# A hybrid model's forward pass: unrolled experts in alternation, and feed-forward weights folded by butterflies

**Profile.** One profiled execution on the slowest core, in us unless ns is written; L12 is line 12 of the kernel. 1 busy time (PEld: TensorE's weight loads), 2 busy tenths in 40 slices (PEclk: granted clock), 3 DMA queues, 4 the chain that ended last, 5 costly groups with the idle time before them and its releaser, 6 DMA issues. The chain is left out here.

```text
span 4199.9 us, 60170 instructions
## 1 busy us (share of the span) xinstructions
PE 3325.2 (79%) x20508; PEld 2123.8 (51%) x20508; DVE 2177.5 (52%) x4985; ACT 1691.8 (40%) x3538; POOL 1273.0 (30%) x1468
## 2 busy tenths in 40 slices
PE   5888889789969898989987989998255389994452
PEld 2344435368844444537873444455145357764342
DVE  2766667332256676753226766674722344547321
ACT  1444546423325555663323555565011155541110
POOL 5324241122222222123231221214177200003573
PEclk9899999989979999999997999998577599995676
DMA  4222122100033223200003322313277300003676
GB/s 125 53 58 53 40 62 47 45 1 0 0 73 71 46 66 66 45 14 0 0 13 74 76 58 51 75 34 101 81 158 152 107 1 1 1 17 122 146 157 177
DMA packets 249288, 258.77 MB, mean 62 GB/s; under 512 B 34768, under 2 KB 224336, under 8 KB 248656
## 3 DMA queue, kind: packets, MB, share of 16 engines
q1 hardware_dynamic: 223024, 215.45, 20.4%
q0 software_dynamic: 24576, 37.77, 5.1%
q10 hardware_dynamic: 1440, 2.36, 0.4%
HBM read 167.44 MB, written 86.84 MB: 61 GB/s over the span
## 5 line engine op out<-in xcount | busy, mean ns | idle before, releaser
L681 DVE TENSOR_REDUCE attn_m<-attn_ps_a 128x1 f32<-128x512 f32 (+3 forms) x1920 | 1108.7, 628 | 348.3 <-PE attn_ps_a L523 201.1
L611 ACT ACTIVATE attn_probs<-attn_ps_s 128x512 f32<-128x512 f32 (+2 forms) x1920 | 941.6, 562 | 402.6 <-PE attn_ps_s L455 322.8
L455 PE MATMUL attn_ps_s<-attn_qs,attn_ks 99*128 99x512 bf16 (+3 forms) x2304 | 696.2, 333 | 129.1 <-ACT attn_probs L611 68.9
L523 PE MATMUL attn_ps_a<-attn_ks,attn_qs 96*128 96x512 bf16 (+3 forms) x2304 | 728.6, 337 | 19.8 <-DVE attn_m L681 11.3
L414 POOL TENSOR_SCALAR_AFFINE_SELECT attn_probs<-attn_probs 128x512 f32<-128x512 f32 x384 | 247.2, 649 | 1067.0 <-ACT attn_probs L611 1063.4
L473 PE MATMUL attn_ps_o<-attn_probs,attn_v_aug 128*32 128x512 f32 (+3 forms) x4608 | 457.6, 516 | 4.4 <-POOL attn_probs L414 4.4
L455 PEld LDWEIGHTS attn_ps_s<-attn_qs,attn_ks 99*128 99x128 bf16 x2304 | 209.2, 98 | 481.9 <-ACT attn_probs L611 185.7
L526 PE MATMUL attn_ps_a<-causal_q,ident_b 128*128 128x128 bf16 x1536 | 316.8, 225 | 0.0
L523 PEld LDWEIGHTS attn_ps_a<-attn_ks,attn_qs 96*128 96x128 bf16 x2304 | 227.6, 99 | 151.5 <-DVE attn_m L681 56.2
L884 POOL TENSOR_TENSOR mlp_mid_lo<-mlp_whole,mlp_mid_hi 128x512 fp32r<-128x512 f32 x128 | 164.1, 1287 | 393.5 <-ACT mlp_mid_hi L901 393.5
L473 PEld LDWEIGHTS attn_ps_o<-attn_probs,attn_v_aug 128*32 128x32 f32 x4608 | 123.3, 112 | 247.6 <-issue 201.6
(11 more groups left out here) (279 smaller groups left out, 6163.0 us busy)
## 6 DMA issues: line engine op xcount, KB each, us to landing
stacks<-attn_cq SPq DMA_DIRECT2D x96, 384.0 KB, 2.4
attn_qs<-stacks SPq DMA_DIRECT2D x576, 64.0 KB, 3.5
attn_ks<-stacks SPq DMA_DIRECT2D x270, 128.0 KB, 4.1
moe1e_w_gu<-in_gate_up SPq DMA_DIRECT2D x64, 192.0 KB, 3.3
moe2e_w_gu<-in_gate_up SPq DMA_DIRECT2D x64, 192.0 KB, 3.3
moe_rows<-moe_rows SPq DMA_DIRECT2D x16, 640.0 KB, 4.3
moe_sums<-moe_zeros SPq DMA_DIRECT2D x2, 4224.0 KB, 17.1
moe_sums<-x_res SPq DMA_DIRECT2D x2, 4096.0 KB, 14.2
```

Of the source, the lines that this page charges most:

```text
L455: mm = nc.tensor.matmul(bank[:, w * i:w * i + w], ks[r][0:KALL, h, 128 * kt:128 * kt + 128], qs[r][0:KALL, c, h, q0 - 512 * c:q0 - 512 * c ...
L523: mm = nc.tensor.matmul(bank[:, w * i:w * i + w], qs[r][0:KSUM, qt // 4, h, 128 * (qt % 4):128 * (qt % 4) + 128], ks[r][0:KSUM, h, k0:k0 + w],
L611: nc.scalar.activation(to, of, ACT.Exp, scale=DH ** -0.5).then_inc(p_ready, 1)
L681: nc.vector.tensor_reduce(to, of, AX.X, ALU.max, negate=False).then_inc(mine(u), 1)
```

**Old kernel.**

- time, median of 3: 4194.89 us (4189.03 to 4196.52)
- profiled execution: time, span: 4201.58 us, 4199.9 us
- busy over the span: TensorE, VectorE, ScalarE, GpSimd: 79%, 52%, 40%, 30%
- stretch 3930 to 4200 us (second expert layer, store): TensorE, GpSimd busy: 118.56, 166.08 of 270 us
- the same stretch: granted TensorE clock, DMA share: 0.68, 0.71
- issue to landing of a transfer, median: gather, scatter: 2.9 us, 4.7 us
- issue to landing: raw down weights, raw up and gate weights: 12.0 us, 8.4 us

**Task.**

```python
def _L0_ffn_ref(...):                       # HIDDEN 256, INTER 1024
    x = fwht(x * SU_ug) / SCALE             # Walsh-Hadamard over 256
    x_up = x @ W_up.T * (Wscale_ug[:INTER] * SCALE)
    x_gate = x @ W_gate.T * (Wscale_ug[INTER:] * SCALE)
    x = jax.nn.silu(x_gate) * x_up
    x = fwht(x * SU_dp) / SCALE             # Walsh-Hadamard over 1024
    return x @ W_down.T * (Wscale_dp * SCALE)

def _L1_ffn_ref(...):                       # E 64 experts, TOP_K 8, CAPACITY C 128
...
    xe = jnp.zeros((E, C, H)).at[flat_e, pos].set(x_rep, mode='drop')
    gu = jnp.einsum('ech,ehf->ecf', xe, gate_up_proj)
    g, u = jnp.split(gu, 2, axis=-1)
    ye = jnp.einsum('eci,eih->ech', jax.nn.silu(g) * u, down_proj)
    y_flat = jnp.where(valid[:, None], ye[flat_e, jnp.minimum(pos, C - 1)], 0.0)
    y = jnp.sum(y_flat.reshape(-1, K, H) * topw.reshape(-1, K)[..., None], axis=1)
```

**Change tried.** The fold of the feed-forward weights does the part of the Hadamard transform that runs across the 128-row pieces as sums and differences on VectorE: three stages of two instructions over half of the down weights each, and for each 512 columns of the up and gate weights one sum and one difference. TensorE then does one product for each 512 columns, 12 in all instead of 160 of 256 or 512 columns. The large loads stay on the sync queue, the down weights first, the small ones go to the scalar queue, and each step waits for its own data.

The experts are written out without a loop. GpSimd alternates one gather with one scatter, that of the expert five before; the multiplications that carried waits and the copies of slot and weight columns are gone. VectorE does an expert's product and its weighting one step apart instead of four and five experts behind. The sums come back in four pieces of eight tiles, each added as it lands.

```diff
...
-        raw_dn = sb("raw_dn", [P, KI, D], F32)
+        sum_ug = sb("sum_ug", [P, KD, 2 * INTER], F32)
+        raw_dn = [sb(f"raw_dn{i}", [P, KI, D], F32) for i in range(2)]
...
-        ps = [pb(f"ps{i}", [P, 512], F32) for i in range(2)]
...
+        ps = [pb(f"ps{i}", [P, 512], F32) for i in range(4)]
+        dn_in, ug_in, had_in, scales_in = sem("dn_in"), sem("ug_in"), sem("had_in"), sem("scales_in")
+        dve, dn_ready, ug_ready = sem("dve"), sem("dn_ready"), sem("ug_ready")
+        folded, scaled = sem("folded"), sem("scaled")
         block = start()
...
+        STAGES = 3
+        jobs = [(w_dn[:, 2 * n:2 * n + 2, :].rearrange("p c n -> p (c n)"), [(c, D) for c in (2 * n, 2 * n + 1)]) for n in range(KI // 2)] + \
+               [(w_ug[:, a1, 512 * c:512 * c + 512], (a1, c)) for c in range(QU) for a1 in range(KD)]
         @block.sync
         def _(sp):
...
+            sp.dma_start(raw_dn[0][:], wdn_dram.rearrange("(k p) n -> p k n", p=P)).then_inc(dn_in, 16)
+            sp.dma_start(raw_ug[:], wug_dram.rearrange("(k p) n -> p k n", p=P)).then_inc(ug_in, 16)
+        @block.scalar
+        def _(act):
+            nc.scalar.dma_start(had[:], had_dram.rearrange("m p n -> p m n")).then_inc(had_in, 16)
+            nc.scalar.dma_start(su_d[:], su_dp).then_inc(scales_in, 16)
+            nc.scalar.dma_start(sc_d[:], scale_dp.partition_broadcast(P)).then_inc(scales_in, 16)
+            nc.scalar.dma_start(su_u[:], su_dram).then_inc(scales_in, 16)
+            nc.scalar.dma_start(sc_u[:], scale_ug.partition_broadcast(P)).then_inc(scales_in, 16)
         @block.tensor
         def _(pe):
...
+            pe.wait_ge(had_in, START + 16)
+            for n, (dst, of) in enumerate(jobs):
+                if n < KI // 2:
+                    pe.wait_ge(dn_ready, START + 2)
+                else:
+                    pe.wait_ge(ug_ready, START + 2 * (of[1] + 1))
+                if n >= 4:
+                    pe.wait_ge(scaled, START + n - 3)
+                if n < KI // 2:
+                    moving = raw_dn[STAGES % 2][:, 2 * n:2 * n + 2, :].rearrange("p c n -> p (c n)")
+                    nc.tensor.matmul(ps[n % 4][:], had[:, 2, :], moving, start=True, stop=True).then_inc(folded, 1)
+                else:
+                    a1, c = of
+                    nc.tensor.matmul(ps[n % 4][:], had[:, 0, :], sum_ug[:, a1, 512 * c:512 * c + 512], start=True, stop=True).then_inc(folded, 1)
         @block.vector
         def _(v):
...
+            step = Steps(v, dve)
+            step.begin(0)
+            def scale(n):
+                dst, of = jobs[n]
                 v.wait_ge(folded, START + n + 1)
...
+                if n < KI // 2:
+                    for i, (c, w) in enumerate(of):
+                        ins = nc.vector.scalar_tensor_tensor(w_dn[:, c, :], ps[n % 4][:, w * i:w * i + w], su_d[:, c:c + 1], sc_d[:], ALU.mult, ALU.mult)
+                else:
+                    a1, c = of
+                    ins = nc.vector.scalar_tensor_tensor(dst, ps[n % 4][:], su_u[:, a1:a1 + 1], sc_u[:, 512 * c:512 * c + 512], ALU.mult, ALU.mult)
+                ins.then_inc(scaled, 1)
+            v.wait_ge(dn_in, START + 16)
+            for stage in range(STAGES):
+                span = 1 << stage
+                lower, upper = (raw_dn[stage % 2][:].rearrange("p (g two s) n -> p g two (s n)", two=2, s=span)[:, :, i, :] for i in range(2))
+                plus, minus = (raw_dn[(stage + 1) % 2][:].rearrange("p (g two s) n -> p g two (s n)", two=2, s=span)[:, :, i, :] for i in range(2))
+                for to, op in ((plus, ALU.add), (minus, ALU.subtract)):
+                    ins = nc.vector.tensor_tensor(to, lower, upper, op)
+                    if stage == STAGES - 1:
+                        ins.then_inc(dn_ready, 1)
+                    else:
+                        step.done(ins)
+                if stage < STAGES - 1:
+                    step.wait()
+            v.wait_ge(ug_in, START + 16)
+            for c in range(QU):
+                at = slice(512 * c, 512 * c + 512)
+                nc.vector.tensor_tensor(sum_ug[:, 0, at], raw_ug[:, 0, at], raw_ug[:, 1, at], ALU.add).then_inc(ug_ready, 1)
+                nc.vector.tensor_tensor(sum_ug[:, 1, at], raw_ug[:, 0, at], raw_ug[:, 1, at], ALU.subtract).then_inc(ug_ready, 1)
+                if c == 0:
+                    v.wait_ge(scales_in, START + 64)
+                scale(c)
+            for n in range(KI // 2, len(jobs)):
+                scale(n)
             v.wait_ge(scaled, START + len(jobs))
...
-    STEP, G, R = 16, 4, 8
+    R, LAG = 8, 5
     ROW = D + E
+    BACK = 4
+    BT = NT // BACK
...
+        def wait_gathered(engine, e):
+            engine.wait_ge(gathered[e % R], 16 * (e // R + 1))
+        def wait_added(engine, e):
+            engine.wait_ge(added[e % 2], 16 * (e // 2 + 1))
         @block.sync
         def _(sp):
-            def step(i, e, m):
-                j = m % R
-                sp.wait_ge(y_psum, count(e - R + 1))
-                sp.dma_start(w_gu[j][:], gate_up_dram[bass.ds(e, 1)].rearrange("o (k p) f -> p (o k) f", p=P)).then_inc(w_landed[j], 16)
-                sp.dma_start(w_dn[j][:], down_dram[bass.ds(e, 1)].rearrange("o f d -> f (o d)")).then_inc(w_landed[j], 16)
-            walk(sp, step, lambda: None)
+            for e in range(E):
+                if e >= R:
+                    sp.wait_ge(y_psum, START + e - R + 1)
+                sp.dma_start(w_gu[e % R][:], gate_up_dram[e].rearrange("(k p) f -> p k f", p=P)).then_inc(w_landed[e % R], 16)
+                sp.dma_start(w_dn[e % R][:], down_dram[e]).then_inc(w_landed[e % R], 16)
             for par in range(2):
-                sp.wait_ge(added[par], 16 * (E // 2))
-                sp.dma_start((x_res, odd)[par][:], sums_dram[par][0:T, :].rearrange("(t p) d -> p t d", p=P)).then_inc(back[par], 16)
+                wait_added(sp, E - 2 + par)
+            for i in range(BACK):
+                for par in range(2):
+                    sp.dma_start((x_res, odd)[par][:, BT * i:BT * i + BT, :],
+                                 sums_dram[par][P * BT * i:P * BT * (i + 1), :].rearrange("(t p) d -> p t d", p=P)).then_inc(back[i], 16)
         @block.gpsimd
         def _(pool):
-            PER = STEP + STEP // G
-            def before(i):
-                return 0 if isinstance(i, int) else PER * i - G
-            def gather(i, e, m):
-                pool.wait_ge(slot_ready, count(e + G))
-                pool.wait_ge(hT_psum, count(e + G - R))
-                pool.wait_ge(weight_ready, count(e + G - R))
-                carry_on_pool(nc, waits_p, 1 + m // G, carried, before(i))
-                for n in range(m, m + G):
-                    nc.gpsimd.indirect_dma_start(rows[n % R][:], None, rows_dram, bass.IndirectOffsetOnAxis(slot[n][:, 0:1], 0))\
-                      .then_inc(gathered[n % R], 16)
-            def scatter(i, e, m, carried_before):
-                n = (m - G) % STEP
-                pool.wait_ge(y_ready, count(e - G + 1))
-                wait_added(pool, i, m, G + 2)
-                carry_on_pool(nc, waits_p, 1 + STEP // G + m, carried, carried_before)
-                nc.gpsimd.indirect_dma_start(sums_dram[n % 2], bass.IndirectOffsetOnAxis(slot[n][:, 0:1], 0), y[n % R][:], None,
-                                             bounds_check=T + P - 1, oob_is_err=True, compute_op=ALU.add).then_inc(added[n % 2], 16)
-            def step(i, e, m):
-                if m % G == 0:
-                    gather(i, e, m)
-                if not isinstance(i, int) or m >= G:
-                    scatter(i, e, m, before(i))
-            def tail():
-                for m in range(G):
-                    scatter(E // STEP, E + m, m, PER * (E // STEP) - G)
-                for par in range(2):
-                    pool.wait_ge(added[par], 16 * (E // 2))
-            nc.gpsimd.memset(waits_p[:], 0.0).then_inc(waits_set, 1)
-            pool.wait_ge(waits_set, START + 1)
-            walk(pool, step, tail)
+            def gather(e):
+                if e >= R:
+                    pool.wait_ge(hT_psum, START + e - R + 1)
+                    pool.wait_ge(y_ready, START + e - R + 1)
+                nc.gpsimd.indirect_dma_start(rows[e % R][:], None, rows_dram, bass.IndirectOffsetOnAxis(slot_token[:, e:e + 1], 0))\
+                  .then_inc(gathered[e % R], 16)
+            def scatter(e):
+                pool.wait_ge(y_ready, START + e + 1)
+                if e >= 2:
+                    wait_added(pool, e - 2)
+                nc.gpsimd.indirect_dma_start(sums_dram[e % 2], bass.IndirectOffsetOnAxis(slot_token[:, e:e + 1], 0), y[e % R][:], None,
+                                             bounds_check=T + P - 1, oob_is_err=True, compute_op=ALU.add).then_inc(added[e % 2], 16)
+            for e in range(E + LAG):
+                if e < E:
+                    gather(e)
+                if e >= LAG:
+                    scatter(e - LAG)
```

(187 more changed lines are left out.)

**Effect.** Run time went down by 2.3%.

| | before | after |
|---|---|---|
| time, median | 4194.37 us (4189.03 to 4196.52) | 4095.55 us (4091.39 to 4097.09) |
| ratio to before, 95% interval | | 0.9765 (0.9748 to 0.9782) |
| span of the profiled execution | 4199.9 us | 4094.7 us |

The account below looks back on a forecast made before the run. GpSimd's issue order with the scatters' landing was taken to bound the expert layers, TensorE the fold. Experts 76, sums' return 13 and fold 27 make 116 us: 4195 - 116 = 4079 us, 8 times in 10 between 4035 and 4125 us.

Parts of the forecast that it names:

- The bound where the change acts: Expert layers: GpSimd's order of issues together with the landing of the scatters, 14.77 us for four experts; fold: TensorE, 45 us.
- The experts' term: Expert layers: an expert falls from 3.69 to 3.1 us; 64 experts times 0.6 us, 38 us a layer, 76 us for two.
- the credit given to the carried waits: GpSimd in the expert layers: without the carried wait, scatter to next gather falls from 1.94 us to 1.7 us.
- The sums' way back: End of an expert layer: in four pieces only one addition of 2.2 us stays behind; 6.5 us less, 13 us for two layers.
- The fold: Feed-forward weights: 21 us of VectorE work instead of 45 us, started on the first load rather than the seventh; 27 us saved.
- VectorE's work: In the fold: butterflies 6.7 us for down weights and 4.5 us for the others, with 10 us of scaling 21 us.
- the earlier start: In the fold: work starts on the first load rather than the seventh, counted as 3 us of the 27 us saved.
- The forecast way to the slower side: Expert layers: alternating transfers delay each other's landing, GpSimd waits every time; 4.4 us an expert, 4245 us; slower had chance 0.04.

**Why the prediction was right, and where it was off.**

The kernel became 99 us faster (ratio 0.9765), forecast was 116 us. The main cause: most of the gain of the two expert layers, the larger part of the whole, comes from the order in which GpSimd issues. A scatter must wait until the one before it to the same sum has landed, 4.6 us from its issue in the median. With four scatters in a row, to two sums in turn, the issues alone would let the third start 3.8 us after the first; it started 5.0 us after it. With a gather between any two scatters, two scatters to the same sum lie 6.4 us apart and the landing is covered. With the old order of four gathers and four scatters put back alone the kernel took 46 us more (4144.7 us), and from the first gather to the first load of the sums its expert layers took 235 and 236 us, against 239 and 240 us before and 213 and 212 us after the change. With that order but four sums, so that no scatter waits for another of its group (half of the results then stay out of the output), 35 of the 46 us were gone again; what was left is a wait for late results, 1.25 us ahead of a fourth scatter. With two sums and every result ready a group of scatters earlier the old order kept its 4144.6 us, and a third scatter started 0.8 us after the first had landed. So with two sums the landing is the reason, and late results are not.

- **The bound where the change acts** was said to be GpSimd's issues together with the scatters' landing. That held: before, the landing stalled every group; after the change GpSimd issues one transfer after the other, 1.29 us a gather and 1.90 us a scatter. Leaving out the weight loads past the first 8 experts, which halved the traffic (184 to 94 GB/s), left the time as it was. The Trainium skill, Perfetto Trace Analysis, section "What 'DMA-bound' means", names as a bound of its own an issuing engine whose sequencer track is solid with DMA slices; the trace agrees, with the constant 0.30 us between two issues as the only gaps in the middle of a layer.
- **The experts' term** was 76 us and came out at 53 us. The step that failed is the credit given to the carried waits (small multiplications on GpSimd ahead of issues): an issue of a scatter was to fall from 1.94 us to the next gather to 1.7 us without them. It fell to 1.90 us, since the small multiplication ran inside the issue ahead of it. With the multiplications put back in the new order the kernel took 14 us more, 0.1 us each. The sum also took away time that it didn't name: 1.33 us for a gather and 1.94 us for a scatter make 3.27 us of the 3.69 us an expert took before. Most of the other 0.42 us is the stall ahead of the third and the fourth scatter, 1.5 us a group of four in the rows of before, and the order removed it. At 3.19 us instead of the 3.1 us of the sum, an expert gains 0.50 us, 32 us a layer. The layers gained 25.6 and 27.6 us; what is missing lies mainly at the start, where that pace doesn't hold: in the first layer the first scatter starts 13.1 us after the first gather with six gathers issued, before it was 13.0 us with eight.
- **The sums' way back** was put at 13 us and saved 15.4 us. One addition of 2.29 us stays behind the last of four pieces instead of 8.89 us, and the transfers themselves take a little less. This is read from the two traces; no run put it back alone.
- **The fold** was put at 27 us and saved 33.7 us in the traces; with the old fold put back alone the kernel took 28 us more, its stretch 31 us. VectorE's work was sized rightly: from 817.2 to 839.0 us it ran almost without a gap, 21.8 us for the 21 us of the sum. The term that was too small is the earlier start: the first sum begins 6.6 us after the first load's issue, where the first product of before began 16.7 us after it. The sum had counted 3 us for that, and it was 10 us.
- **The whole**: 4079 us stood against 4095.6 us measured. The direction and the places were right; of 116 us the experts gave 23 us less and the two other terms 9 us more, and the rest lies in layers that the change doesn't touch and in the spread of the runs. That the sum missed by 17 us and not by 23 us is luck: two misses of opposite sign. The forecast way to the slower side, landings that grow until GpSimd waits each time, didn't come: the scatter's median landing is 4.6 us after the change, 4.7 us before. The gather's did grow, from 2.9 to 3.9 us, but in the middle of a layer GpSimd still waited for no result.

The rows of issues on GpSimd have to be read with care: a scatter's row lasts 1.59 us while its data land 4.6 us after its start. The Trainium skill, Perfetto Trace Analysis, section "DMA Instruction — SWDGE (GPSIMD)", says that the end shown is that of making descriptors and not of moving the data; the trace agrees with these two numbers. The wait itself can't simply be dropped: the Trainium skill, DMA: Bandwidth & Descriptors, section "Rules for kernel authors", states that an accumulating DMA loses another write to the same bytes that lands between its read and its write, and asks to wait for the earlier one. No run here tried that.

**What to carry to other kernels.**

Where an engine issues transfers that wait for each other's landing, put issues that don't wait between them until landing is covered; here one gather between any two scatters was enough, and it was worth 46 us where the removal of 160 small instructions beside it was worth 14 us. A row's busy time is no price: take the time from the start of one issue to the start of the next, with and without the instruction. A releaser named by a profile can be a later increment of the same semaphore, so count whose event it is, and move the suspected event in time to see whether the wait moves.

**What the hardware showed unexpectedly.**

The granted TensorE clock followed GpSimd's order of issues. It was 0.73 from 3925 to 4130 us of the kernel before and 0.92 from 3850 to 4030 us after the change; with the old order of four gathers and four scatters put back alone it was 0.74 from 3870 to 4070 us. The windows of before and of that run (start and end, length, then busy us of TensorE, its weight loads, VectorE, ScalarE, GpSimd; granted clock, DMA share, GB/s):

```profile
3925.00:4130.00 205.00, 113.32 (x656) 101.08 (x655) 47.06 (x216) 35.11 (x110) 155.10 (x180) 0.73 0.73 157
```

```profile
3870.00:4070.00 200.00, 118.75 (x691) 106.17 (x689) 41.08 (x116) 37.04 (x115) 138.73 (x109) 0.74 0.77 167
```

TensorE's busy share hardly differs: 113.32 of 205 us before, 118.75 of 200 us with the old order, 109.08 of 180 us after. What differs is how the work is spread. With the old order the transposes of the second layer waited for their rows 16 times, 6 us each, and did the work of four experts between; after the change they waited 48 times, 1.7 us each. A product of the up weights took 329 ns in the mean before and with the old order, and 295 ns after. This isn't what shortened the layers: with the old order and four sums the clock was still 0.75 from 3870 to 4070 us, and 35 of the 46 us were back.
